# Spreading the code rows of a graph kernel's edge loop by broadcasting DMA reads instead of matmuls

### What does this kernel compute?

```python
h = jnp.maximum(_layernorm(x), 0.0)
m_ij = relu(concat([h[src], h[dst]], axis=1) @ W0.T + b0)     # 41250 x 512
x = x + segment_sum(m_ij, src, 1250)
h = jnp.maximum(_layernorm(x), 0.0)
out = segment_sum((h @ W1.T)[src] * edge_weight[:, None], dst, 1250)
x = x + where(out >= 0, out, alpha * out)
```

### What does the change do?

A DRAM buffer `edge_rows` is added. Once ScalarE has copied `row_d` and `row_s` out of PSUM, SyncE's queue writes them to it. Then for each group and each of the two rows it reads the 1 KB row back with a broadcast over 125 partitions, into one of two buffers for each kind (`SPREADS = 2`); the read for group g waits for the square of group g - 2. ScalarE's squares read these bf16 tiles in SBUF instead of f32 in PSUM. The spread matmuls, their waits and the PSUM tile `spread_ps` are gone. (`BN` is 125, `NGRP` 108, `GRP * P` 512.)

```diff
+    rows_dram = nc.dram_tensor("edge_rows", [2, NGRP, GRP * P], BF16).ap()
...
-        row_s = sb("row_s", [NGRP, GRP * P], BF16, scope)
-        row_d = sb("row_d", [NGRP, GRP * P], BF16, scope)
+        spread = [sb(f"spread{k}", [BN, GRP * P], BF16, scope) for k in range(2)]
+
+        with ExitStack() as rows:
+            row_s = sb("row_s", [NGRP, GRP * P], BF16, rows)
+            row_d = sb("row_d", [NGRP, GRP * P], BF16, rows)
+        spread += [sb(f"spread{k}", [BN, GRP * P], BF16, scope) for k in range(2, 2 * SPREADS)]
...
-        spread_ps = psum_scope.enter_context(nc.psum_tensor("spread_ps", [BN, GRP * P], F32))
...
+            @block.sync
+            def _(sp):
+                for f, row in enumerate((row_d, row_s)):
+                    sp.wait_ge(rows_out, f + 1)
+                    sp.dma_start(rows_dram[f], row[:]).then_inc(rows_stored[f], 16)
+                for g in range(NGRP):
+                    for f in range(2):
+                        k = g % SPREADS * 2 + f
+                        if g == 0:
+                            sp.wait_ge(rows_stored[f], 16)
+                        if g >= SPREADS:
+
+                            sp.wait_ge(squared, (g - SPREADS) * 2 + f + 1)
+                        sp.dma_start(spread[k][:], rows_dram[f, g:g + 1, :].to_broadcast([BN, GRP * P])).then_inc(spread_in[k], 16)
...
-                def spread(row, g):
-
-                    pe.matmul(spread_ps[:], ident_b[0:NGRP, bass.ds(g, 1)].to_broadcast([NGRP, BN]), row[:],
-                              start=True, stop=True).then_inc(spread_ready, 1)
-
...
-                        if j == 0 and not last:
-
-                            pe.wait_ge(squared, g * 2 + 2)
-                            spread(row_d, g + 1)
-                        if j == 1 and not last:
-
-                            pe.wait_ge(squared, g * 2 + 3)
-                            spread(row_s, g + 1)
-
...
-                pe.wait_ge(rows_out, 1)
-                spread(row_d, 0)
                 pe.wait_ge(rows_out, 2)
-                pe.wait_ge(squared, 1)
-                spread(row_s, 0)
                 group(0, 0, offsets(0), first=True)
...
-                def square_of(n):
-
-                    act.wait_ge(spread_ready, n)
-                    act.activation(square[:], spread_ps[:], ACT.Square, bias=minus_no[0:BN, :]).then_inc(squared, 1)
+                def square_of(k, f, turn):
+
+                    act.wait_ge(spread_in[k * 2 + f], turn * 16 + 16)
+                    act.activation(square[:], spread[k * 2 + f][:], ACT.Square, bias=minus_no[0:BN, :]).then_inc(squared, 1)
...
                         if j == 0 and not last:
                             act.wait_ge(turned, g * 2 + 2)
-                            square_of(g * 2 + 3)
+                            square_of(1 - k, 0, turn)
```

More of the change, by code:

```diff
@@ L41 @@
 GRP = 4
+SPREADS = 2
 PAIR = 2
@@ L811, in build @@
         hots_w = sem("hots_w")
-        spread_ready = sem("spread_ready")
+        rows_stored = [sem(f"rows_stored{f}") for f in range(2)]
+        spread_in = [sem(f"spread_in{k}") for k in range(2 * SPREADS)]
         squared = sem("squared")
@@ L1004, in copy_weights, with group @@
                     act.copy(pair_w[h][:], m_ps[:]).then_inc(m_copied, 1)
-                def group(g, k, start=None, last=False):
+                def group(g, k, turn, start=None, last=False):
                     for j in range(GRP):
@@ L1021, in group @@
                             act.wait_ge(turned, g * 2 + 3)
-                            square_of(g * 2 + 4)
+                            square_of(1 - k, 1, turn)
                         if j == 2 and start != 0:
@@ L1030, in _ @@
                     act.copy(row[:], edge_ps[f][0:NGRP, :]).then_inc(rows_out, 1)
-                square_of(1)
+                square_of(0, 0, 0)
                 one_hot_of(1, turned_d[0])
                 act.wait_ge(turned, 1)
-                square_of(2)
+                square_of(0, 1, 0)
                 one_hot_of(2, turned_s[0])
                 for g in range(UNROLL + 2):
-                    group(g, g % 2, start=g)
+                    group(g, g % 2, (g + 1) // 2, start=g)
                 with act.Fori(1, (NGRP - 4) // UNROLL) as it:
                     for i in range(UNROLL):
-                        group(it * UNROLL + 2 + i, i % 2)
-                group(NGRP - 2, 0)
-                group(NGRP - 1, 1, last=True)
+                        group(it * UNROLL + 2 + i, i % 2, it * (UNROLL // 2) + (3 + i) // 2)
+                group(NGRP - 2, 0, (NGRP - 1) // 2)
+                group(NGRP - 1, 1, None, last=True)
                 copy_weights(NGRP - 2, 1)
```

### Where does the old version spend its time?

One profiled execution on the slowest core, in us unless ns is written; L12 is line 12 of the kernel. 1 busy time (PEld: TensorE's weight loads), 2 busy tenths in 40 slices (PEclk: granted clock), 3 DMA queues, 4 the chain that ended last, 5 costly groups with the idle time before them and its releaser, 6 DMA issues. The chain is left out here.

```text
span 1150.9 us, 22667 instructions
## 1 busy us (share of the span) xinstructions
PE 1059.2 (92%) x5051; PEld 834.8 (73%) x5052; DVE 969.1 (84%) x1780; ACT 822.6 (71%) x1690; POOL 738.2 (64%) x1060
## 2 busy tenths in 40 slices
PE   3388898989799999999999999999999999969997
PEld 3176666766578888888888888888888888847776
DVE  7889898986669999999999999999999999974443
ACT  3766666657578888888888888888888888855210
POOL 5478888778577777777767677777777777650000
PEclk9579999999989999999999999999999999989999
DMA  4000000000000000000000000000000000010011
GB/s 170 27 3 2 3 3 3 3 3 2 17 1 1 0 0 0 0 0 0 0 0 0 0 0 0 0 0 0 0 0 0 0 0 0 0 33 4 9 36 45
DMA packets 9532, 10.52 MB, mean 9 GB/s; under 512 B 5243, under 2 KB 5718, under 8 KB 9499
## 3 DMA queue, kind: packets, MB, share of 16 engines
q1 hardware_dynamic: 4635, 9.78, 2.6%
q0 software_dynamic: 4864, 0.33, 1.6%
HBM read 6.65 MB, written 3.15 MB: 9 GB/s over the span
## 5 line engine op out<-in xcount | busy, mean ns | idle before, releaser
L860 POOL TENSOR_TENSOR M<-M,pair_w 125x125 f32 x432 | 221.0, 512 | 201.2 <-DVE pair_w L1070 161.7
L1084 DVE SCALAR_TENSOR_TENSOR msg_lo<-edge_ps,msg_hi 128x512 fp32r<-128x512 f32 x432 | 294.4, 687 | 58.6 <-ACT msg_hi L1012 52.3
L1012 ACT ACTIVATE msg_hi<-edge_ps 128x512 fp32r<-128x512 f32 x432 | 259.0, 599 | 106.7 <-PE edge_ps L935 106.6
L358 POOL DMA_INDIRECT edge_table<-fields,row_no x150 | 197.3, 1315 | 65.7 <-issue 61.0
L890 PE MATMUL node_ps<-msg_hi,hot_s 128*125 128x512 f32 x432 | 211.0, 489 | 0.2 <-DVE msg_lo L1084 0.2
L599 PE MATMUL psum<-hot_tile,lane_piece 125*128 125x432 f32 x540 | 149.7, 390 | 31.9 <-ACT lane_piece L702 31.1
L702 ACT ACTIVATE lane_piece<-hot_lane,fields 125x128 fp32r<-125x128 bf16 x420 | 134.8, 392 | 60.7 <-DVE hot_lane L436 60.3
L929 PE MATMUL edge_ps<-b_hi,turned_d 125*128 x432 | 174.4, 404 | 1.3 <-issue 1.3
L930 PE MATMUL edge_ps<-b_lo,turned_d 125*128 x432 | 171.1, 396 | 0.0
L891 PE MATMUL node_ps<-msg_lo,hot_s 128*125 128x512 f32 x432 | 170.4, 394 | 0.0
L935 PE MATMUL edge_ps<-a_lo,turned_s 125*128 x432 | 170.3, 394 | 0.0
(11 more groups left out here) (213 smaller groups left out, 1838.0 us busy)
## 6 DMA issues: line engine op xcount, KB each, us to landing
S<-in_x_dram SPq DMA_DIRECT2D x1, 2500.0 KB
out_dram<-result SPq DMA_DIRECT2D x10, 250.0 KB
edge_table<-fields,row_no POOLq DMA_INDIRECT x150
w_in<-in_L_gnn_W_dram SPq DMA_DIRECT2D x1, 2048.0 KB, 11.7
w_in<-in_L_gnn_W_dram SPq DMA_DIRECT2D x1, 1024.0 KB, 5.3
edge_table<-zeros SPq DMA_DIRECT2D x1, 432.0 KB, 31.9
raw<-edge_table SPq DMA_DIRECT2D x1, 432.0 KB, 3.0
src_i<-in_src_dram SPq DMA_DIRECT2D x1, 161.1 KB
```

The costliest lines, as they stand in the source:

```text
L358: pool.indirect_dma_start(table_dram[:, :], bass.IndirectOffsetOnAxis(ap=row_no[:, c:c + 1], axis=0), fields[:, c, 0:TABLE_FIELDS], None). ...
L860: pool.tensor_tensor(part, part, pair_w[h][:, j, 0, 0:BN], ALU.add).then_inc(m_added, 1)
L1012: act.activation(msg_hi[j][:], edge_ps[j][:], ACT.Relu).then_inc(hi_ready, 1)
L1084: dve.scalar_tensor_tensor(out=msg_lo[j][:], in0=edge_ps[j][:], scalar=0.0, in1=msg_hi[j][:].bitcast(F32), op0=ALU.max, op1=ALU.subtract). ...
```

### How long did it take before?

| | before |
|---|---|
| time, median of 3 runs | 1154.58 us (1152.33 to 1157.19) |
| the profiled execution's own time | 1152.84 us |
| its span in the profile | 1150.9 us, 22667 instructions |
| PE (TensorE matmul) busy | 1059.2 us, 92%, 5051 matmuls |
| DVE (VectorE) busy | 969.1 us, 84% |
| ACT (ScalarE) busy | 822.6 us, 71% |
| POOL (GpSimd) busy | 738.2 us, 64% |
| granted TensorE clock, mean | 0.971 |

### What did the forecast say?

The prediction took TensorE to bound the edge loop, with VectorE close behind. From 1154.6 us it took off 35 us for the loop and added 5 us for the start, giving 1125 us, range 1107 to 1146 us.

### Did it help?

The kernel now needs 1.7% less time.

The changed kernel takes 1134.97 us (median of 4 runs, 1134.12 to 1136.78) beside 1155.69 us for the kernel before on the same chip (1152.33 to 1157.19): a ratio of 0.9827, 95% interval 0.9802 to 0.9853, or about 20 us less.

The account below looks back on a forecast made before the run.

Parts of the forecast that it names:

- TensorE bounds the loop, and at most 50 us can be had: Edge loop: TensorE busy all 200 us; without two 0.23 us spread matmuls a group needs 6.01 us instead of 6.47.
- About 6.15 us a group, 35 us saved: Edge loop: the group period falls from 6.47 to about 6.15 us, 0.32 x 108 = 35 us saved.
- VectorE stands close behind: Edge loop: VectorE, busy 5.98 us a group and handing tiles back and forth with TensorE, keeps both from running full.
- The start costs about 5 us: Before the first edge matmul: rows go to DRAM and back, 2 to 3 us each trip, about 5 us in all.
- the clock has to rise after the sort in either kernel: After the sort's tail: TensorE's clock must rise both before and after the change; no separate time was given.
- The reads in the loop are hidden: Edge loop: 250 packets a group at 0.10 us over 16 engines take 1.6 us, issued about two groups before their square.
- Reads on few engines instead of 16 would be far worse: Row reads in the loop: if spread over few engines instead of 16, the result would be far worse; no size given.
- ScalarE's squares stay as they were: Edge loop: ScalarE's two squares a group stay; no time change was given for them.
- The strongest other way, that the period stays at 6.47 us (1160 us): Edge loop: ScalarE's high part, VectorE's low part and the sums hold the period; only the start's 5 us shows.
- the loop's term: The forecast sum's saving in the edge loop: 35 us over 108 groups.

### Why was the prediction right, and where it missed?

The main cause: two spread matmuls left each of 108 groups on TensorE, the engine that holds the loop. That took 0.43 us of work out of a group, of which 0.21 came through as time (6.49 to 6.28 us, 22.8 us over the loop); the rest turned into a new wait of TensorE for ScalarE's copy out of a single PSUM tile, `m_ps`. With that copy put ahead of ScalarE's square in the changed kernel the wait was gone and the time fell from 1135.0 to 1121.8 us. The start gave 4.5 us back, because the rows of codes have to go to DRAM and return before the first edge matmul.

- **TensorE bounds the loop, and at most 50 us can be had.** Right. Its matmuls stood at a steady pitch of 0.23 us, and the removal shortened the loop by 22.8 us. The bound was a little high: with 0.43 us a group instead of 0.46 it is 46 us.
- **About 6.15 us a group, 35 us saved.** This is the step that missed. It was 6.28 us a group, and 22.8 us. The 6.15 stood between what TensorE alone needs and no gain at all, and no row gave it. The reason given, that VectorE stands close behind and the two can't both run full, was wrong too. With part of VectorE's work taken away alone the time didn't move (1134.7 us beside 1135.0). With ScalarE's copy of `m_ps` put ahead of its square the time fell by 13 us, and VectorE then ran 98% busy, so being close behind was no limit at 6.28 us. That the period then came to 6.15 us, the figure predicted, is chance: the prediction had neither the copy nor the swap. In the timeline of before, the copy of that tile ended at 706.81 and the matmul that overwrites it started at 707.27. When it has to wait it starts 0.14 us after the copy's end (705.93 to 706.07 in the changed kernel), so it could have come 0.32 us sooner and no more. The matmul behind it then comes 0.08 us late (0.31 us after it instead of 0.23), and the copy itself comes 0.04 us later (2.11 us after the start of the edge matmul instead of 2.07). That leaves 0.20 us, and 0.21 was measured. The rows to read were those of the copy and of that matmul, 0.46 us apart in the kernel before; the prediction read busy shares.
- **The start costs about 5 us.** Right: 4.5 us in the traces. With the first group alone spread by matmuls again, the stretch from the code transposes to the last edge matmul was 4.4 us shorter. The store took 1.85 us until the first read could be issued, the read 3.05 us until its square. The Trainium skill's page "DMA: Bandwidth & Descriptors", in its section "Latency and other measured facts", puts the fixed cost of a DMA at some 2 us, most of it the round trip of the write receipt; the first of these two trips, of 108 KB, comes near it, and the second, of 125 KB, is longer. The prediction also said that the clock has to rise after the sort in either kernel. It did, at a granted 1.00 from 323.6 us before and from 330.6 us after, and the later rise cost nothing that shows: with the first group spread by matmuls it rose at 324.1 us, and the loop took 677.8 us beside 677.7.
- **The reads in the loop are hidden.** Right. With all reads from the third group on left out, the time was 1137.0 us and the count of matmuls in 200 us the same 893. No square behind those of the first group waited for a read: from 600 to 900 us a read's last packet ended 2.4 us after its issue on average, and its square came 11.8 us after the issue. The packets took 0.05 us each, not the 0.10 of the sum.
- **Reads on few engines instead of 16 would be far worse.** Not borne out. In the changed kernel's trace a read of 125 rows is 125 packets of 1 KB and five short ones, while a store of 108 rows has 12 short ones. At most eight packets of one read were under way at once, and from the first to the last they took 1.63 us, where 16 engines at 0.05 us a packet would need 0.4 us, an estimate from these numbers. That points to fewer engines than 16, perhaps five; the trace doesn't name them. It cost nothing, as the read still ended long before its square.
- **ScalarE's squares stay as they were.** Nearly. They read bf16 from SBUF instead of f32 from PSUM and took 719 ns on average instead of 686, and they lie on the chain to the copy: from the square's start to the copy's it was 0.61 us (704.75 to 705.36) instead of 0.57 (705.66 to 706.23).
- **The strongest other way, that the period stays at 6.47 us (1160 us).** It named the chain of high part, low part and sums. The chain that did appear is a neighbour, high part, square and copy, and it took back 0.21 us of 0.43, not all.

The sum came out 1125 us for 1135 us measured, inside the range of 1107 to 1146: the loop's term was 12 us too large. That it came so near is in part luck: the 35 us were a guess between 0 and 50, and the wait that set the size of the gain was not in it.

### What carries over to other kernels?

Where an engine runs its work in order and full, what comes off it between handing a tile out and needing it back is worth no more than the time by which the tile had come back early: look for the single buffers it refills, and measure from the releaser's end to the instruction that needs it. In this kernel that slack was 0.32 us a group, for 0.43 us of work removed. Then look whether the change has freed an order that was forced before. Here one swap of two ScalarE instructions, which costs 36 us with the spread matmuls in place, gains 13 us once the reads have replaced them.

### What did the runs show of the hardware?

- A busy column of 200.00 of 200 us hid a wait of some 0.21 us a group; the idle time before the weight loads showed it (30.5 us in 400 us instead of 11.5).
- ScalarE's square of 125 x 512 elements took 719 ns from bf16 in SBUF and 686 ns from f32 in PSUM, 33 ns apart. The Trainium skill's page "Perfetto Trace Analysis", section "Optimizing Scalar/DVE Operations", gives ScalarE a per-instruction overhead of about 93 ns on SBUF and 51 ns on PSUM, 42 ns apart, and says that these are engine-busy times, about half of what a profile shows as latency. The traces agree in direction: the durations are 33 ns apart, and the starts of a square and of the copy behind it 613 ns instead of 569 on average, 44 ns apart. The source's type differs as well, and no run separates the two.
- 250 KB a group of broadcast reads, 41 GB/s, slowed no other engine by an amount that shows: 893 matmuls in 200 us with them and without. Nothing is said by that of reads that would fill the 16 engines; the mean busy share was 0.12.
- VectorE's operations with both inputs in SBUF varied here, those with one in PSUM hardly did. With the copy ahead of the square, in the whole loop (min/median/max ns):

```profile
L1078 DVE TENSOR_TENSOR hot_s<-iota,local_s x108: 672/840/1135, 316.9 to 985.1; 128x504 fp32r<-128x504 f32 x108
```

beside 670/679/693 ns for the low part, which reads PSUM, in the same kernel. The Trainium skill's page "GPSIMD Engine Reference", section "Key points", says that GpSimd shares its SBUF interfaces with VectorE and that they contend where VectorE has two SBUF inputs. The trace agrees as far as it goes: from 560 to 960 us VectorE's join of `pair_w` took 408 ns on average where GpSimd was busy for less than 30% of it, and 557 ns where it was busy for more than 70%. GpSimd's own weighing takes 599 to 1105 ns. No run took GpSimd's work away to prove it.
